# Layer 0 of a cross-interaction kernel: matmuls nine banks behind their product, rotations through DRAM, an unsplit first quad

**Profile.** One profiled execution on the slowest core, in us unless ns is written; L12 is line 12 of the kernel. 1 busy time (PEld: TensorE's weight loads), 2 busy tenths in 40 slices (PEclk: granted clock), 3 DMA queues, 4 the chain that ended last, 5 costly groups with the idle time before them and its releaser, 6 DMA issues.

```text
span 1456.8 us, 22338 instructions
## 1 busy us (share of the span) xinstructions
PE 1291.1 (89%) x5952; PEld 1011.5 (69%) x5952; DVE 1181.9 (81%) x3638; ACT 809.1 (56%) x2426; POOL 981.3 (67%) x962
## 2 busy tenths in 40 slices
PE   0078888999999999999999999999999999999997
PEld 0056666776877778676877778677787768777776
DVE  3069999988888887988889887988889888888860
ACT  1135565656456655566556664566555664566542
POOL 7647777776777776776777776777667764554540
PEclk9999999999999999999999999999999999999998
DMA  8221131213121130213212131212312131211200
GB/s 251 68 74 48 50 75 41 54 33 66 43 61 47 48 77 19 53 40 71 55 50 58 36 66 27 61 48 56 70 35 53 33 70 45 58 46 45 34 1 15
DMA packets 107464, 79.47 MB, mean 55 GB/s; under 512 B 52778, under 2 KB 79404, under 8 KB 107260
## 3 DMA queue, kind: packets, MB, share of 16 engines
q1 hardware_dynamic: 96090, 72.91, 19.5%
q0 software_dynamic: 9984, 2.58, 1.9%
q10 hardware_dynamic: 1264, 2.56, 0.6%
HBM read 15.84 MB, written 5.74 MB: 15 GB/s over the span
## 4 chain that ended last, share of the span: by engine, by line
PE 56%; DVE 30%; issue 8%; POOL 3%; ACT 2%; SPq 1%; DMA 1%; DVEq 0%; ACTq 0%; POOLq 0%
PE u_ps L445 34%; DVE parts L694 19%; PE x_ps L420 10%; DVE z_lo L628 5%; PE post_ps L469 4%; PE post_ps L462 3%; POOL xg L365 3%; DVE parts L690 2%; PE post_ps L478 2%; DVE z_ps L637 1%; PE a_ps L406 1%; PE post_ps L486 1%; SPq L301 1%; DVE s_quad L650 1%; ACT xp L537 1%
## 5 line engine op out<-in xcount | busy, mean ns | idle before, releaser
L694 DVE SCALAR_TENSOR_TENSOR parts<-u_ps,xp,parts 128x128 f32<-128x128 f32 x2816 | 782.9, 342 | 127.8 <-PE u_ps L445 122.9
L257 POOL TENSOR_TENSOR parts<-parts 128x1024 f32<-128x1024 f32 x508 | 618.8, 1218 | 326.3 <-ACT parts L609 215.7
L609 ACT ACTIVATE parts<-u_ps,xp 128x128 f32<-128x128 f32 x1920 | 553.2, 370 | 424.9 <-PE u_ps L445 423.8
L445 PE MATMUL u_ps<-w_hi,x_hi 128*128 128x512 f32 (+1 forms) x1280 | 550.8, 430 | 12.7 <-DVE parts L694 5.5
L445 PE MATMUL u_ps<-w_hi,x_lo 128*128 128x512 f32 (+1 forms) x1280 | 500.2, 391 | 0.0
L445 PE MATMUL u_ps<-w_lo,x_hi 128*128 128x512 f32 (+1 forms) x1280 | 499.7, 390 | 0.0
L365 POOL DMA_INDIRECT xg<-tbl,ids_sb x312 | 301.9, 968 | 90.7 <-issue 71.1
L445 PEld LDWEIGHTS u_ps<-w_hi,x_hi 128*128 128x128 f32 x1280 | 241.9, 189 | 86.6 <-DVE parts L694 27.3
L445 PEld LDWEIGHTS u_ps<-w_hi,x_lo 128*128 128x128 f32 x1280 | 241.3, 188 | 53.4
L445 PEld LDWEIGHTS u_ps<-w_lo,x_hi 128*128 128x128 f32 x1280 | 242.4, 189 | 46.4
L552 ACT ACTIVATE z_hi<-z_ps 117x512 fp32r<-117x512 f32 (+1 forms) x224 | 135.1, 603 | 130.9 <-DVE z_ps L637 128.7
(11 more groups left out here) (53 smaller groups left out, 590.1 us busy)
## 6 DMA issues: line engine op xcount, KB each, us to landing
x_rot<-xt SPq DMA_DIRECT2D x640, 78.0 KB
x2r<-x SPq DMA_DIRECT2D x256, 32.0 KB
xg<-tbl,ids_sb POOLq DMA_INDIRECT x312
w_twice<-L_rec_f SPq DMA_DIRECT2D x4, 760.5 KB
x_rows<-xp SPq DMA_DIRECT2D x8, 320.0 KB, 3.9
blk<-x_rows SPq DMA_DIRECT2D x128, 20.0 KB
wt_sb<-W_top SPq DMA_DIRECT2D x1, 768.0 KB, 14.0
x<-w_twice SPq DMA_DIRECT2D x4, 136.5 KB
```

The source lines that it names most:

```text
L257: eng.tensor_tensor(s[:, to:to + count], s[:, to:to + count], s[:, of:of + count], ALU.add).then_inc(add_step, 1)
L445: last = pe.matmul(out, x1[:, q % 2, r * P:(r + 1) * P], w[:, cols], start=(k == 0), stop=(k == 2))
L609: act.activation(parts[:, i % 2, features_of(True, i, u) + k, :], u_ps[s % RING][:, k * M:(k + 1) * M], ACT.Copy, scale=xp[:, j % 2, i, f: ...
L694: dve.scalar_tensor_tensor(acc, prod, x0, acc, ALU.mult, ALU.add).then_inc(dve_part, 1)
```

**Old kernel.**

| | value |
|---|---|
| median time | 1458.15 us |
| profiled execution, span | 1458.6 us, 1456.8 us |
| TensorE busy, whole span | 1291.1 us (89%) |
| VectorE busy | 1181.9 us (81%) |
| ScalarE busy | 809.1 us (56%) |
| GpSimd busy | 981.3 us (67%) |
| busy between 600 and 800 us: TensorE, VectorE, ScalarE, GpSimd | 189.66, 175.54, 119.58, 147.45 us |
| mean granted TensorE clock, share of 2.4 GHz | 0.995 |
| chain that ended last | TensorE 56%, VectorE 30%, issue 8%, GpSimd 3%, ScalarE 2% |

**Reference program.**

```python
e = jnp.stack([tbl_0[ids[:, 0]], ..., tbl_38[ids[:, 38]]], axis=1)   # (1024, 39, 16)
x0 = xk = e
for W in (f0, f1, f2):                        # (39*39,128), (128*39,128), (128*39,128)
    z = jnp.einsum('bfd,bgd->bfgd', x0, xk).reshape(b, f * g, d)
    cur = jnp.einsum('bpd,pm->bmd', z, W)
    outs.append(cur)
    xk = cur
z = jnp.sum(jnp.concatenate(outs, axis=1), axis=-1)
h = jnp.concatenate([z, dense_ctx], axis=1)
h = jnp.maximum(h @ W_top1 + b_top1, 0.0)
h = jnp.maximum(h @ W_top2 + b_top2, 0.0)
y = h @ W_top3
```

**Patch.** In layer 0's schedule the low part comes three slots after the product instead of four, and the matmuls nine slots after it instead of six; the transposes and their copy come two slots earlier. The copy of the transposed quad keeps 78 of 117 rows, goes to DRAM in one transfer, and comes back as the seven chunks in seven transfers, after a wait for the first; before, 20 transfers from SBUF to SBUF did it. The first quad of all is multiplied in plain float32, one matmul per chunk, with no high and low parts. The permutation of the gathered rows into `xp` is cut into four, one per quad. The gathers take their indices from `ids_all` itself, its first group loaded first; GpSimd's three memsets go to VectorE; the gathers ahead are spread over 13 tiles instead of 15. The low part of the layer 1 filter is formed bank by bank against a copy in PSUM. Declarations of semaphores and waits whose counts merely follow are cut.

```diff
@@ -72,20 +72,23 @@
...
-T_AT, XT_AT = -14, -12
+T_AT, XT_AT = -16, -14
 Z_AT = [-4 + 4 * c for c in range(CHUNKS)]
 HI_AT = [at + 2 for at in Z_AT]
-LO_AT = [at + 4 for at in Z_AT]
-L0_AT = [at + 6 for at in Z_AT]
-X1H_AT, X1L_AT, S0_AT = L0_AT[-1] + 1, L0_AT[-1] + 3, L0_AT[-1] + 6
+LO_AT = [at + 3 for at in Z_AT]
+L0_AT = [at + 9 for at in Z_AT]
+X1H_AT, X1L_AT, S0_AT = L0_AT[-1] + 1, L0_AT[-1] + 2, L0_AT[-1] + 4
...
-XP_SLOT = 95
-GATHER_TILE, GATHER_TILES = 10, 15
+XP0_AT = [XT_AT - QSLOTS + 1 + k for k in range(QUADS - 1)]
+XP_SLOT = [94 + 4 * q for q in range(QUADS)]
+
+GATHER_LAST, GATHER_FROM = 8, 11
+GATHER_TILES = GATHER_LAST + TILES - GATHER_FROM
...
-        xt = sb("xt", [RPC * F, COLS])
+        xt = sb("xt", [2 * F, COLS])
...
+        z0 = parts[0:RPC * F].rearrange("p a s m -> p (a s m)")[:, 0:CHUNKS * COLS].rearrange("p (c n) -> p c n", n=COLS)
...
+        xt_rows = nc.dram_tensor("xt_rows", (2 * F, COLS), FP32).ap()
...
-            sp.dma_start(ids_all[:], ids.rearrange("(j p) f -> p j f", p=P)).then_inc(ids_in, 16)
+            sp.dma_start(ids_all[:, 0, :], ids[0:P, :]).then_inc(ids0_in, 16)
...
+            sp.dma_start(ids_all[:, 1:GROUPS, :], ids[P:B, :].rearrange("(j p) f -> p j f", p=P)).then_inc(ids_in, 16)
...
-                for r in range(ROT):
-                    c, k = divmod(r, RPC)
-                    sp.dma_start(x_rot[F * k:F * (k + 1), c, :], xt[r:r + F, :]).then_inc(rot_in[c], 16)
+                sp.dma_start(xt_rows, xt[:]).then_inc(xt_rows_in, 16)
+                sp.wait_ge(xt_rows_in, 16 * (n + 1))
+                for c in range(CHUNKS):
+                    stretches = bass.AP(tensor=xt_rows.tensor, offset=xt_rows.offset + RPC * c * COLS,
+                                        ap=[[COLS, slabs_of(c)], [COLS, F], [1, COLS]])
+                    sp.dma_start(x_rot[0:rows_of(c), c, :], stretches).then_inc(rot_in[c], 16)
...
-            pool.memset(xp[:, :, :, XW - 1:XW], 1.0).then_inc(zeroed, 1)
-            pool.memset(dense_t[:], 0.0).then_inc(zeroed, 1)
-            pool.memset(wt1_sb[:, 3, :], 0.0).then_inc(zeroed, 1)
-
-            def gather(f):
-                pool.indirect_dma_start(xg[:, D * f:D * (f + 1)], None, tables[f],
-                                        bass.IndirectOffsetOnAxis(ap=ids_sb[:, f:f + 1], axis=0)).then_inc(gathered, 16)
-
-            def take_ids(g):
-                reach(pool, gathered, 16 * F * g)
-                pool.tensor_copy(ids_sb[:], ids_all[:, g, :]).then_inc(ids_ready, 1)
-                pool.wait_ge(ids_ready, g + 1)
-                pool.sem_inc(pool_passed, 1)
-
             def gathers(g, first, last):
                 if first == 0:
-                    reach(pool, xp_ready, g)
-                    take_ids(g)
+                    reach(pool, xp_ready, QUADS * g)
                 for f in range(first, last):
-                    gather(f)
+                    pool.indirect_dma_start(xg[:, D * f:D * (f + 1)], None, tables[f],
+                                            bass.IndirectOffsetOnAxis(ap=ids_all[:, g, f:f + 1], axis=0)).then_inc(gathered, 16)
 
...
+            pool.wait_ge(ids0_in, 16)
+            gathers(0, 0, F)
             pool.wait_ge(ids_in, 16)
-            gathers(0, 0, F)
-            gathers(1, 0, spread(TILES - GATHER_TILE))
+            gathers(1, 0, spread(TILES - GATHER_FROM))
...
-                if q == 0:
-                    pe.wait_ge(xp_ready, g + 1)
+                pe.wait_ge(xp_ready, n + 1)
                 reach(pe, z_ready, CHUNKS * n)
...
-                pe.wait_ge(z_hi_ready, CHUNKS * n + c + 1)
-                pe.wait_ge(z_lo_ready, CHUNKS * n + c + 1)
                 rows, k = rows_of(c), (CHUNKS * q + c) % 2
+                if n == 0:
+
+                    pe.wait_ge(z_ready, c + 1)
+                    pe.matmul(x1_ps[:], vs[0:rows, c, :], z0[0:rows, c, :],
+                              start=(c == 0), stop=(c == CHUNKS - 1)).then_inc(l0_done, 1)
+                    return
+                pe.wait_ge(z_hi_ready, CHUNKS * (n - 1) + c + 1)
+                pe.wait_ge(z_lo_ready, CHUNKS * (n - 1) + c + 1)
                 terms = ((v_hi, z_hi), (v_lo, z_hi), (v_hi, z_lo))
                 for i, (v, zz) in enumerate(terms):
                     last = pe.matmul(x1_ps[:], v[0:rows, c, :], zz[0:rows, k, :],
...
-                act.activation(xp[:, g % 2, :, 0:RPC * F].rearrange("p d (r f) -> p d r f", f=F),
-                               xg[:].rearrange("p (f d) -> p d f", d=D).unsqueeze(2).broadcast_to([P, D, RPC, F]),
+                act.activation(xp[:, g % 2, TQ * q:TQ * (q + 1), 0:RPC * F].rearrange("p d (r f) -> p d r f", f=F),
+                               xg[:].rearrange("p (f d) -> p d f", d=D)[:, TQ * q:TQ * (q + 1), :].unsqueeze(2).broadcast_to([P, TQ, RPC, F]),
                                ACT.Copy).then_inc(xp_ready, 1)
 
...
-                    reach(act, z_ready, CHUNKS * n)
-                    act.activation(xt[:], a_ps[0:RPC * F, :], ACT.Copy).then_inc(xt_copied, 1)
-                if chunk_due(j, s, HI_AT):
+                    reach(act, xt_rows_in, 16 * n)
+                    act.activation(xt[:], a_ps[0:2 * F, :], ACT.Copy).then_inc(xt_copied, 1)
+                if chunk_due(j, s, HI_AT) and chunk_due(j, s, HI_AT)[1] > 0:
...
-            act.activation(w1_hi[:], w1_stage, ACT.Copy).then_inc(w1_hi_ready, 1)
+            for u in range(BANKS):
+                fs = bank_features(u)
+                cols, n = slice(fs[0] * M, (fs[-1] + 1) * M), len(fs) * M
+                reach(act, w1_lo_ready, u - RING + 1)
+                act.activation(w1_hi[:, cols], w1_stage[:, cols], ACT.Copy).then_inc(w1_hi_ready, 1)
+                act.activation(u_ps[u % RING][:, 0:n].bitcast(F32R), w1_stage[:, cols], ACT.Copy).then_inc(w1_bank_ready, 1)
...
             for c in range(CHUNKS):
                 last = act.activation(v_hi[0:rows_of(c), c, :], vs[0:rows_of(c), c, :], ACT.Copy)
             last.then_inc(v_hi_ready, 1)
-            act.wait_ge(zeroed, 3)
-            permute_x0(0)
-            act.wait_ge(xp_ready, 1)
+            permute_x0(0, 0)
             for s in before_group0():
                 ahead(0, s)
-            act.wait_ge(w1_lo_ready, 1)
+                if s in XP0_AT:
+                    permute_x0(0, XP0_AT.index(s) + 1)
+            act.wait_ge(w1_lo_ready, BANKS)
...
-                    if s == XP_SLOT and j + 1 < GROUPS:
-                        permute_x0(j + 1)
+                    if s in XP_SLOT and j + 1 < GROUPS:
+                        permute_x0(j + 1, XP_SLOT.index(s))
...
-                if chunk_due(j, s, LO_AT):
+                if chunk_due(j, s, LO_AT) and chunk_due(j, s, LO_AT)[1] > 0:
                     c, n, q, _ = chunk_due(j, s, LO_AT)
                     rows, k = rows_of(c), (CHUNKS * q + c) % 2
-                    dve.wait_ge(z_hi_ready, CHUNKS * n + c + 1)
+                    dve.wait_ge(z_hi_ready, CHUNKS * (n - 1) + c + 1)
                     reach(dve, l0_done, CHUNKS * n + c - 1)
                     dve.tensor_tensor(z_lo[0:rows, k, :], z_ps[0:rows, :], z_hi[0:rows, k, :].bitcast(FP32),
                                       ALU.subtract).then_inc(z_lo_ready, 1)
...
-                    dve.wait_ge(rot_in[c], slabs_of(c) * 16 * (n + 1))
-                    reach(dve, z_lo_ready, CHUNKS * n + c)
-                    dve.tensor_tensor(z_ps[0:rows, :], a_ps[0:rows, :], x_rot[0:rows, c, :],
+                    dve.wait_ge(rot_in[c], 16 * (n + 1))
+                    reach(dve, z_lo_ready, CHUNKS * (n - 1) + c)
+                    dve.tensor_tensor(z0[0:rows, c, :] if n == 0 else z_ps[0:rows, :], a_ps[0:rows, :], x_rot[0:rows, c, :],
                                       ALU.mult).then_inc(z_ready, 1)
...
+            dve.memset(xp[:, :, :, XW - 1:XW], 1.0).then_inc(zeroed, 1)
+            dve.memset(dense_t[:], 0.0).then_inc(zeroed, 1)
+            dve.memset(wt1_sb[:, 3, :], 0.0).then_inc(zeroed, 1)
...
-            dve.wait_ge(w1_hi_ready, 1)
-            dve.tensor_tensor(w1_lo[:], w1_stage, w1_hi[:].bitcast(FP32), ALU.subtract).then_inc(w1_lo_ready, 1)
+            for u in range(BANKS):
+                fs = bank_features(u)
+                cols, n = slice(fs[0] * M, (fs[-1] + 1) * M), len(fs) * M
+                dve.wait_ge(w1_bank_ready, u + 1)
+                dve.tensor_tensor(w1_lo[:, cols], w1_stage[:, cols], u_ps[u % RING][:, 0:n], ALU.subtract).then_inc(w1_lo_ready, 1)
```

More of the change, by code:

```diff
@@ L123, in build @@
         ids_all = sb("ids_all", [P, GROUPS, F], INT32)
-        ids_sb = sb("ids_sb", [P, F], INT32)
         xg = sb("xg", [P, F * D])
         xp = sb("xp", [P, 2, D, XW])
-        xt = sb("xt", [RPC * F, COLS])
+        xt = sb("xt", [2 * F, COLS])
         x_rot = sb("x_rot", [RPC * F, CHUNKS, COLS])
@@ L169, in build @@
         mlp_in = sem("mlp_in")
+        ids0_in = sem("ids0_in")
         ids_in = sem("ids_in")
-        ids_ready = sem("ids_ready")
```

(37 more changed lines are left out.)

**Predicted.** Neither TensorE nor VectorE is full; they hold each other up through the ring of four banks and layer 0. The sum was 1458 - 45 (lag) - 15 (start) = 1398 us, between 1370 and 1430.

**Outcome.** Run time went down by 4.9%.

The changed kernel takes 1387.57 us (median; 1386.52 to 1387.81) against 1458.1 us before: ratio 0.9514, interval 0.9498 to 0.9531, so 70.5 us less. The profiled execution took 1386.52 us with a span of 1384.7 us.

The account below looks back on a forecast made before the run.

Parts of the forecast that it names:

- The main cause: Layer 0: TensorE stands at a chunk's matmuls until VectorE has made the low part, 63.8 us in 98 waits.
- The lag's term: Layer 0's matmuls nine slots behind the product: 63.8 us of waits vanish, part returns as ring waits; 70% counted, minus 45 us.
- VectorE's 115.8 us without a bank: Steady stretch: after TensorE's stalls at layer 0's matmuls VectorE runs dry, 115.8 us in all.
- The start's term: Start, before layer 1 begins at 88.82 us: gathers, permutation, DRAM way and unsplit chunks together minus 15 us.
- the gathers: Start: their chain loses memsets and index copy, and one gather of 6.03 us instead of 0.94: minus 6.5 us.
- the quartered permutation: Start: a quarter of the 3.35 us permutation is enough to begin, minus 2.5 us.
- The third: Start, first issue to first product: two DRAM transfers in a row replace 4.4 us, adding 2 us.
- unsplit, chunks follow at 1.2 us: Start, first product to layer 1: about 11 us with the conversions instead of 19, minus 8 us.
- The rival: DRAM transfers miss the ten slots; VectorE waits some 2 us in each of 32 quads, 64 us: about 1470; slower 0.05.

**Why the prediction was right, and which of its steps were not.**

The prediction was 1398 us, between 1370 and 1430; 1387.6 was measured. The main cause was named rightly. Of the two terms of the sum, 45 us for the lag and 15 us for the start, one was 26 us too small and the other was lost whole, so it is partly luck that the total came within 11 us.

**The main cause is the lag of layer 0's matmuls.** The matmuls of a chunk come nine slots behind its product instead of six, and its low part three instead of four. With that alone put into the kernel before, the time is 1385.8 us against 1456.9; with everything but the lag it is 1451.1. TensorE stood 63.8 us in 98 stalls at layer 0's matmuls, until VectorE had got through its evictions to the low part. With the matmuls far enough behind, the ring of four banks has already made TensorE wait for those evictions, and the stall has no line in the trace any more. In the changed kernel seven slots of lag do as well as nine (1385.9 against 1387.6 us), so it is the cover that counts and not the distance; nothing was tried between the old order, with the matmuls two slots behind the low part, and seven, with four.

**The lag's term was too small.** The prediction let 30% of the 63.8 us come back as waits for the ring and counted 45 us; the lag alone measured 71 us. The return was 15.4 us of 66.8 (23%, not 30%). What the term left out is that a stall costs more than its wait: the matmul before it drains with none behind it, and the ones after it start up anew, 0.23 us a stall by the matmuls' starts in the trace of before. TensorE's busy time fell by 20.7 us with the lag alone, close to what 98 such stalls make; a mean granted clock of 0.998 in that execution against 0.995 before has a small part in it. Idle less 51.4 us and busy less 20.7 make 72.1 us; the span fell by 73.2. The Trainium skill, page "TensorE: Matmul & The Clock Gate", section "Step-by-step: what each phase is for", says that in a stream the drain of one matmul overlaps the fill of the next and that an isolated one can't hide it; the trace agrees, with 0.23 us a stall. The prediction also read all of VectorE's 115.8 us without a bank as a consequence of the stalls. That holds for a part: with the lag alone VectorE's dry spells on banks, both lines together, went from 136.1 to 115.0 us.

**The start's term, minus 15 us, was lost, all of it.** Layer 1 began at 89.46 us, 0.6 us later than before. Two of its four steps came out near their sizes: the gathers ended so that the permutation began 7.2 us sooner (6.5 forecast), and the quartered permutation gave 2.4 (2.5 forecast). The third was too small: the way through DRAM took 3.6 us more to the first product (2 forecast). The step that failed is "unsplit, chunks follow at 1.2 us": it timed the engines and took the chunks for granted. They landed 3.2 us apart, and from first product to layer 1 it took 25.7 us, 6.7 more than before, where 8 less were forecast. With the same reads from DRAM in 20 transfers of 39 rows, chunks came 1.3 us apart, layer 1 began at 72.82 us, 16 us sooner than before the change, and the kernel took 1357.3 us. From first product to layer 1 it took 12.1 us there, against about 11 forecast. So the engines' part was sized about rightly, and the form of the seven transfers, three stretches in each, ate it: 16.6 us in the start and 12.4 behind it (1295.2 against 1282.9 us from layer 1's first matmul to the end). During the first reads the DMA engines were in use for 0.26 of their time and moved 67 GB/s, against 0.47 and 131 GB/s with 20 transfers. On the average 2.9 packets of 2 KB were under way at a time, against 8.9, and a packet took 84 ns (median) either way. The Trainium skill, page "DMA: Bandwidth & Descriptors", section "Why a DMA increments its semaphore by 16 and not by 1", says that a transfer is spread over the largest number of engines, up to 16, that divides the slowest dimension of both sides. By that rule 3 stretches against 117 rows get 3 engines, and 39 rows against 39 get 13. The trace agrees for the seven, with three packets under way for 73% of the time, and does not contradict it for the 20; no run here shows which engines carried a transfer. A read of the same bytes in seven transfers with another outer dimension was not tried.

**The rival, that the way through DRAM makes VectorE wait in every quad and costs 64 us or more, was real but small.** VectorE did wait 22.0 us ahead of products, in 15 quads, and the loss behind the start, against the reads in 20 transfers, was 12.4 us, no more. With 20 transfers 1.8 us of this wait are left, so it belongs to the form of the reads and not to DRAM. The rival's price of about 1470 us does not follow from the prediction's own terms either: 1398 and 64 make 1462.

**What the prediction did not price is the quartered permutation of later groups.** Put back into one slot, it cost 12.9 us (1375.1 against 1362.3 us, both with the rotations in SBUF), with TensorE's waits for ScalarE's evictions back. In the changed kernel this gain and the 12.4 us of slow reads about cancel, which is why the lag alone and the whole change take the same time (from layer 1's first matmul to the end, 1295.7 and 1295.2 us). That they cancel is worked out from these two differences; no run has the seven reads with the permutation in one slot.

**What to carry to other kernels.**

When an engine stalls on a piece made by an engine that has other work ahead of it, move the piece back until the waits it has anyway already cover it, and price a stall of TensorE at its wait plus a drain and refill. Fewer and larger transfers are not faster in themselves: look at the shape of each, its outer dimension first, and compare the pace at which the pieces land, not the time to the first. When half a change turns out to give nothing, look for two parts that cancel.

**What the runs showed of the hardware that was not expected.**

A 234 KB read of three stretches took 3.2 us in a row of such reads (about 75 GB/s), while three reads of 78 KB of the same rows took 1.3 us; a 2 KB packet took 84 ns (median) in both, but 2.9 packets were under way at a time in the one and 8.9 in the other. And the DMA queue was busy 8.17 us with 20 reads of 39 rows out of DRAM, 0.41 us each, but with the same 20 out of SBUF it took 35.87 us for 40 transfers, waits included, with a median of 743 ns each against 371 ns over the run: with the rotations in SBUF the pace of the chunks, 2.4 us, is about three such issues. Why an issue out of SBUF takes twice as long stays open; no run was made for it.
